# Eight-core adaLN and FFN kernel: the softmax over the experts made before the layers, its weights spread behind the products of x

**Profiler page.** How to read it: one execution, slowest core, us unless ns; L and a number is a source line. 1 busy time by engine, 2 the same in 40 slices (tenths; PEclk the granted TensorE clock), 3 DMA queues, 4 the chain that set the end, 5 groups by cost and what they waited for, 6 DMA issues and landing times.

```text
span 93.3 us, 1929 instructions; the slowest of 8 cores (92.4 to 93.3 us)
## 1 busy us (share of the span) xinstructions
PE 86.3 (93%) x778; PEld 74.4 (80%) x778; DVE 60.5 (65%) x127; ACT 44.9 (48%) x90; POOL 12.4 (13%) x23
## 2 busy tenths in 40 slices
PE   5999999999997979999999999999999999999540
PEld 5999678996996969989899895775677879789430
DVE  0017542802778999999999999978084600874890
ACT  5101246822629798999897539700000236313800
POOL 1009000000040000000000000049895000000000
PEclk9999999999999999999999999999999999999997
DMA  1889999999999998999996000000000000005006
GB/s 11 206 202 266 314 295 341 314 242 214 399 403 323 314 351 283 343 330 365 332 332 258 39 0 7 0 0 0 0 0 0 0 0 7 0 0 220 5 4 221
DMA packets 5728, 16.19 MB, mean 174 GB/s; under 512 B 804, under 2 KB 1576, under 8 KB 5592
## 3 DMA queue, kind: packets, MB, share of 16 engines
q1 hardware_dynamic: 5576, 15.71, 52.4%
q10 hardware_dynamic: 144, 0.36, 1.8%
HBM read 15.02 MB, written 1.05 MB: 172 GB/s over the span
## 4 chain that ended last, share of the span: by engine, by line
issue 37%; DMA 16%; PE 16%; SPq 14%; POOL 9%; DVE 3%; DVEq 1%; ACT 1%; POOLq 0%
DMA pc<-packC 16%; PE ps L908 4%; SPq L288 4%; POOL mixed L351 3%; SPq L295 3%; POOL mixed L353 3%; POOL mixed L355 2%; SPq L306 2%; PE ps L930 2%; SPq L298 2%; PE ps L885 1%; PE ps L961 1%; POOL agg L358 1%; SPq L299 1%; PE ps L887 1%
## 5 line engine op out<-in xcount | busy, mean ns | idle before, releaser
L830 PE MATMUL ps<-xsH,wL 128*128 128x256 f32 x88 | 23.6, 292 | 1.1 <-DVE wL L532 1.1
L831 PE MATMUL ps<-xsH,wH 128*128 128x256 f32 x88 | 22.5, 278 | 0.0
L830 PEld LDWEIGHTS ps<-xsH,wL 128*128 128x128 f32 x88 | 16.5, 188 | 2.5 <-DVE wL L532 1.5
L836 PE MATMUL ps<-xsL,wH 128*128 128x256 f32 x88 | 17.3, 278 | 0.0
L831 PEld LDWEIGHTS ps<-xsH,wH 128*128 128x128 f32 x88 | 16.5, 188 | 0.0
L836 PEld LDWEIGHTS ps<-xsL,wH 128*128 128x128 f32 x88 | 13.4, 188 | 0.0
L749 PE MATMUL ps<-warm 128*128 128x128 bf16 x124 | 10.6, 259 | 1.0 <-POOL warm L332 1.0
L532 DVE TENSOR_TENSOR wL<-wraw,wH 128x1024 fp32r<-128x1024 f32 x9 | 11.0, 1218 | 0.7 <-ACT wH L397 0.7
L749 PEld LDWEIGHTS ps<-warm 128*128 128x128 bf16 x124 | 9.8, 121 | 1.4 <-POOL warm L332 1.0
L439 ACT ACTIVATE flT<-ps 128x512 f32<-128x512 f32 (+1 forms) x5 | 2.5, 509 | 16.1 <-PE ps L908 16.0
L397 ACT ACTIVATE wH<-wraw 128x1024 fp32r<-128x1024 f32 x9 | 9.6, 1063 | 0.0
(11 more groups left out here) (150 smaller groups left out, 135.5 us busy)
## 6 DMA issues: line engine op xcount, KB each, us to landing
wraw<-w SPq DMA_DIRECT2D x10, 512.0 KB, 15.3
w2raw<-w SPq DMA_DIRECT2D x7, 512.0 KB, 19.3
xT<-xT SPq DMA_DIRECT2D x1, 1024.0 KB, 10.9
x<-xn SPq DMA_DIRECT2D x2, 512.0 KB, 18.2
out<-fl SPq DMA_DIRECT2D x3, 256.0 KB, 2.1
pc<-packC SPq DMA_DIRECT2D x1, 596.0 KB, 14.9
xg<-xg SPq DMA_DIRECT2D x2, 264.0 KB, 6.3
xg<-xg SPq DMA_DIRECT2D x4, 132.0 KB, 6.8
```

The lines of the kernel that those rows point to most:

```text
L830: pe.matmul(to, lo, xsH[:, f], start=(f == 0 and m == 0 and not last), stop=False, skip_group_check=True)
L831: pe.matmul(to, hi, xsH[:, f], start=False, stop=False, skip_group_check=True)
L836: ins = pe.matmul(to, wH[:, i % WRING, at:at + P], xsL[:, f], start=False, stop=(last and f == FT - 1), skip_group_check=True)
```

**Old kernel.**

| what | value |
|---|---|
| time, median of 2 runs | 101.9 us (101.71 to 102.09) |
| the profiled execution's own time | 95.06 us |
| its span, slowest of 8 cores | 93.3 us (92.4 to 93.3) |
| granted TensorE clock, by core | 0.982 to 1.0 |
| TensorE (PE) busy | 86.3 us, 93% |
| VectorE (DVE) busy | 60.5 us, 65% |
| ScalarE (ACT) busy | 44.9 us, 48% |
| GpSimd (POOL) busy | 12.4 us, 13% |

**Task.**

```python
# x: (32, 64, 1024); conv, context, bias, then ffn
x = x + ffn(conv(x) + context + bias)           # ffn: silu(w1 y) * (w3 y), then w2, all with LoRA
# second stage, embedding = cond_128 (32, 128)
h = gelu(embedding @ W0 + b0)
h = gelu(h @ W1 + b1)
att = softmax(h @ W2 + b2, axis=-1)             # (32, 8)
agg_w = einsum('bk,koi->boi', att, weight)      # (32, 64, 64)
agg_b = att @ bias_k
flat = einsum('boi,bih->boh', agg_w, x) + agg_b[:, :, None]
scores = softmax(flat @ router_weight.T + router_bias)      # 64 experts, the 8 best are kept
x = x + flat * sum(top8) + top8_dense @ expert_bias
```

**Patch.** The maximum, the exponential, the sum and the division of the softmax over the eight experts move from the end of the layers to the stretch between the first and the second block. The two products that spread the weights move from the midst of `second` to right behind `products`, into other columns of another bank, and their copy `attB` moves with them. The small load of `pick` is issued earlier. ScalarE uses Exp once more ahead of Silu, and keeps the use of Exp behind the layers. GpSimd's mixing gets a wait for the low part of the fourth block of `w2`.

```diff
--- before.py
+++ after.py
@@ -297,6 +297,7 @@
             for e in range(2):
                 sp.dma_start(wraw[:, 0, own_w(e)], w_d[0][:, own_w(e)]).then_inc((in_w_half, in_w[0])[e], 16)
             sp.dma_start(pa[:], packA).then_inc(in_a, 16)
+            sp.dma_start(pick[:], pick_d).then_inc(in_pick, 16)
             load_w(1)
             sp.dma_start(ashT[:], ash_d).then_inc(in_ash, 16)
             sp.dma_start(xT[:], xT_d).then_inc(in_xT, 16)
@@ -307,7 +308,6 @@
             load_w(3)
             sp.dma_start(a2n[:], a2_d).then_inc(in_a2, 16)
             load_w(4)
-            sp.dma_start(pick[:], pick_d).then_inc(in_pick, 16)
             load_w(5)
             sp.dma_start(pc[:], packC).then_inc(in_c, 16)
             for i in range(6, UP):
@@ -362,6 +362,7 @@
             pool.wait_ge(in_c, 16)
             pool.wait_ge(attB_ok, 1)
             pool.wait_ge(zero_agg, 1)
+            pool.wait_ge(w2L_ok, 4)
             for p in range(PAIRS):
                 mixing(p)
 
@@ -473,6 +474,8 @@
             hidden_cond(0)
             split_w(1)
             hidden_cond(1)
+            spark_of(1, ACT.Exp)
+            attention()
             spark_of(2, ACT.Silu)
             act.wait_ge(yT_ps, 1)
             act.activation(yst[:], ps[:, 6, 0:TOK], ACT.Copy).then_inc(yst_ok, 1)
@@ -492,8 +495,7 @@
                     round_w2(i - 4)
                 if i >= 3 and i % 2 == 1:
                     round_h((i - 3) // 2)
-            spark_of(1, ACT.Exp)
-            attention()
+            spark_of(3, ACT.Exp)
             round_h(FULL - 1)
             act.wait_ge(in_eb, 16)
             act.activation(ebH[:], ebn[:], ACT.Copy).then_inc(ebH_ok, 1)
@@ -631,6 +633,14 @@
             split_w(1)
             dve.wait_ge(in_ash, 16)
             dve.tensor_reduce(partA[:], ashT[:, :, PAD:YC:TAPS].rearrange("p t r -> p r t"), AX.X, ALU.add).then_inc(partA_ok, 1)
+            dve.wait_ge(att_ps, 1)
+            dve.tensor_copy(attl[:], ps[0:NS, 4, 8:8 + KEXP]).then_inc(attl_ok, 1)
+            dve.wait_ge(attl_ok, 1)
+            dve.tensor_reduce(atts[:, 0:1], attl[:], AX.X, ALU.max, negate=True).then_inc(att_max, 1)
+            dve.wait_ge(att_exp, 1)
+            dve.reciprocal(atts[:, 2:3], atts[:, 1:2]).then_inc(att_rs, 1)
+            dve.wait_ge(att_rs, 1)
+            dve.tensor_scalar(att[:], att[:], atts[:, 2:3], None, ALU.mult).then_inc(att_ok, 1)
             dve.wait_ge(sumA_ps, 1)
             dve.tensor_copy(sumA[:], ps[:, 5, 32:32 + LR]).then_inc(sumA_ok, 1)
             dve.wait_ge(sumA_ok, 1)
@@ -640,8 +650,8 @@
                 .then_inc(cbz_step, 1)
             dve.wait_ge(cbz_step, 1)
             dve.tensor_scalar(cbz[:], cbz[:], SCALING, None, ALU.mult).then_inc(cbz_ok, 1)
-            dve.wait_ge(att_ps, 1)
-            dve.tensor_copy(attl[:], ps[0:NS, 4, 8:8 + KEXP]).then_inc(attl_ok, 1)
+            dve.wait_ge(attB_ps, 1)
+            dve.tensor_copy(attB[:].rearrange("p n k -> p (n k)"), ps[:, 4, 16:16 + PAIRS * KEXP]).then_inc(attB_ok, 1)
 
             split_w_half(2, 0)
             dve.wait_ge(y_ps, 1)
@@ -685,9 +695,6 @@
                 if i == 5:
                     dve.wait_ge(in_c, 16)
                     dve.tensor_reduce(sumrwP[:], rwT.rearrange("p t e -> p e t"), AX.X, ALU.add).then_inc(sumrwP_ok, 1)
-                if i == 7:
-                    dve.wait_ge(attl_ok, 1)
-                    dve.tensor_reduce(atts[:, 0:1], attl[:], AX.X, ALU.max, negate=True).then_inc(att_max, 1)
                 if i >= 2 and i % 2 == 0:
                     fold_h((i - 2) // 2)
                 if i >= 4 and i % 2 == 0:
@@ -696,14 +703,8 @@
                     split_w2(0)
                     split_w2(1)
             split_w2(2)
-            dve.wait_ge(att_exp, 1)
-            dve.reciprocal(atts[:, 2:3], atts[:, 1:2]).then_inc(att_rs, 1)
-            dve.wait_ge(att_rs, 1)
-            dve.tensor_scalar(att[:], att[:], atts[:, 2:3], None, ALU.mult).then_inc(att_ok, 1)
             split_h(FULL - 1)
             split_w2(3)
-            dve.wait_ge(attB_ps, 1)
-            dve.tensor_copy(attB[:].rearrange("p n k -> p (n k)"), ps[:, 2, 0:PAIRS * KEXP]).then_inc(attB_ok, 1)
             split_w2(4)
             split_w2(FULL)
             dve.wait_ge(z2_ps, 1)
@@ -858,7 +859,7 @@
                 pe.wait_ge(in_pick, 16)
                 pe.wait_ge(att_ok, 1)
                 for p in range(PAIRS):
-                    ins = pe.matmul(ps[:, 2, p * KEXP:(p + 1) * KEXP], pick[:, p, :], att[:], start=True, stop=True)
+                    ins = pe.matmul(ps[:, 4, 16 + p * KEXP:16 + (p + 1) * KEXP], pick[:, p, :], att[:], start=True, stop=True)
                 ins.then_inc(attB_ps, 1)
 
             def router_sums():
@@ -998,10 +999,11 @@
             pe.wait_ge(cb_ok, 1)
             pe.matmul(ps[:, 5, 32:32 + LR], ones[:], partA[:], start=True, stop=True).then_inc(sumA_ps, 1)
             products(range(LT))
+            spread_attention()
             layer(1, 2, False)
             products_by_row()
             layer(1, 3, False)
-            pe.wait_ge(attl_ok, 1)
+            pe.wait_ge(attB_ok, 1)
             pe.wait_ge(sumA_ok, 1)
             pe.wait_ge(wL_half, 2)
             layer(2, 0, False)
@@ -1041,8 +1043,6 @@
             for s in range(FULL - 1):
                 for d in range(ND):
                     second(0, d, range(s, s + 1))
-                if s == 1:
-                    spread_attention()
             z2_units(range(UNITS - 2, UNITS)).then_inc(z2_ps, 1)
             router_sums()
             for d in range(ND):
```

**Outcome.** The kernel now needs 1.1% less time.

| what | before | changed |
|---|---|---|
| time, median of 21 and 24 runs | 101.71 us | 101.2 us |
| ratio, first comparison | | 0.9894, interval 0.9841 to 0.9947 |
| ratio, timed again, 17 and 6 runs | | 0.9927, interval 0.9904 to 0.9949 |
| the profiled execution's own time, beside its span | 95.06 us, 93.3 us | 96.11 us, 94.3 us; again 94.75 us, 93.0 us |
| median span of its 8 cores | 92.85 us | 92.75 us; again 92.40 us |

The plain medians mix executions at a higher and a lower granted clock, so the ratios, which leave the lower ones out, are what is read here. The kernel became faster by about 0.7%, at most 1.6%, which is clear of the noise and well within 2%.

What follows compares the result with a forecast made beforehand. The prediction took TensorE, busy 93% of the span, to bound the kernel where the change acts. Its terms, +0.6 - 0.6 - 0.5, summed to -0.5 us; it took 101.3 us, 80% within 100.6 to 102.2 us.

Steps and rivals of the forecast that it cites:

- The early softmax is free: Between first and second block: the softmax chain fits ScalarE's 3.61 us idle time, weights ready before TensorE finishes x's products.
- The spreading costs 0.6 us at both places: TensorE, behind the products of x and in the second matrix: +0.6 us new, -0.6 us old, so it cancels.
- The mixing starts about 1.2 us earlier: GpSimd: mixing starts about 1.2 us before its old 61.85 us, the fourth low part ending near 60.0 to 60.5 us.
- VectorE's wait of 1.39 us goes: VectorE, at the mixed bias: the 1.39 us wait disappears with the earlier mixing, so the residual is made earlier.
- TensorE loses most of its 0.56 us wait: TensorE, waiting for the residual: most of 0.56 us goes, entered in the sum as -0.5 us.
- The danger named for the slower side: Before the second block: pick's load or the softmax is late for the spreading; TensorE waits a microsecond, slower side 102.9 us.
- The other fear: Load queue: the extra issue holds the weight blocks back, an alternative cause on the slower side, put at 102.9 us.

**Why the prediction was right, and where its terms were off.**

The forecast was 101.3 us, from a sum of -0.5 us (off the 101.9 us known then the sum gives 101.4), by three steps: the early softmax is free, the spreading costs the same at either place, and an earlier mixing frees TensorE of its last wait. Measured were 101.2 us, and a ratio to the kernel before of 0.9894 (0.9841 to 0.9947) and, timed again, 0.9927 (0.9904 to 0.9949). TensorE's stretches add up to -0.59 us, or 0.6% of the profiled time of 95 us. Time and direction came out as forecast; of the steps one term was mis-sized and one wait didn't go, and that 101.2 lies so near 101.3 is in part luck.

**The main cause.** The kernel is bound by TensorE, and TensorE has less to do and to wait for in the second matrix. Two small products that spread the softmax's weights left it there (-0.74 us) and came back behind the products of x (+0.53 us); and the mixing, done earlier against TensorE, took away its wait ahead of the first turned mixes (-0.38 us). With the spreading alone put back, the ratio was 0.9985 (0.9936 to 1.0034), and both parts of the gain and the cost behind the products were gone. With the mixing alone started one low part of `w2` later, the wait ahead of the turned mixes was back (+0.28 us in the stretch from the product with sel to them, 5.36 for 5.08 us). With the two products made once more at the old place and the mixing left early, only the 0.74 us came back.

**The early softmax is free: right.** ScalarE's idle 3.61 us took two table loads of 1.28 us and the exponential, and 1.33 us were left. TensorE did not wait for the weights.

**The spreading costs 0.6 us at both places: mis-sized.** This is the term that was off. The spreading costs 0.53 us behind the products of x and 0.74 us between matmuls of 512 columns. The forecast took the duration of the spreading's own row, 0.61 us, twice; the price is the distance between the starts of the neighbours, with and without it. So the move pays 0.21 us where the forecast had zero. That the cost in the second matrix counts in full was shown apart: the two products made a second time there, with nobody waiting for them, took the ratio from 0.9927 to 1.0018 on the same chip.

**The mixing starts about 1.2 us earlier: nearly right, with a wrong reference.** On core 1 it started only 0.32 us earlier in the trace (61.53 against 61.85 us), since TensorE's first z2 product came 0.69 us later there; from that product on it is 1.01 us earlier. But TensorE no longer runs the spreading behind it and reaches the product with sel 0.74 us sooner, so against the work that the mixing has to meet it starts 0.27 us and ends 0.45 us earlier (4.14 us behind the product with sel before, 3.69 us now). Most of the 1.01 us only keeps the mixing abreast of a TensorE that is itself 0.74 us earlier. The forecast also took VectorE's wait of 0.56 us, the copy of 0.17 us and the division together and let the fourth low part end near 60.0 to 60.5 us without them; of the three only the division (59.11 to 59.44 us, 0.33 us) stands ahead of that low part, the wait and the copy stand between it and the mixing, so the end worked out from these rows is 60.65 us.

**VectorE's wait of 1.39 us goes: missed.** It fell to 0.90 us. VectorE, which follows the product with sel, came to it earlier by TensorE's 0.74 us, so only the 0.45 us by which the mixing gained on that product came off, with 0.05 us by which VectorE's subtraction before the wait ran longer beside GpSimd (1.27 for 1.22 us). That wait was also not the measure of the gain: with GpSimd's new wait taken out, so that the mixing started some 33 us sooner, VectorE waited 0.00 us, and TensorE's stretch ahead of the turned mixes stayed at 5.08 us.

**TensorE loses most of its 0.56 us wait: right in kind, a little large.** The stretch from the product with sel to the first turned mix became 0.28 us shorter, and the turned mixes ran 0.10 us shorter, 0.38 us in all against the 0.5 us forecast. The 0.56 us were the idle time of the weight loads, of which a part is ordinary pace. The two errors of size, 0.21 us too little for the spreading and 0.12 us too much here, nearly cancel, which is luck.

**The danger named for the slower side was the real one.** The forecast said that the small load of pick might not be there in time. With that load alone left in its old place TensorE waited up to 3.9 us, the granted clock fell to half for 6 us behind that wait, and the kernel was 7.2% slower (6.5% to 7.8%) than the kernel before. That is near 7 us, where the forecast gave this way 1 us. The issue order is a part of the change that carries it. The other fear, that the extra issue in the load queue holds the weight blocks back, didn't come true: the layers took 33.12 us in both kernels.

**What stays open.** The first comparison gave 1.06% and the second 0.73%, and the trace bears 0.6%. The 0.6% lies in both intervals. What the first may have beyond 0.6% isn't in the traces; they leave only the part ahead of the products of x for it, where the landing of the loads differs by 1 to 2 us from core to core and from run to run. The earlier mixing's share of the gain is shown by the stretches and not by the time: with the mixing started one low part later the ratio was 0.9948 (0.9907 to 0.999), an interval that reaches into both of the changed kernel's.

**What to carry to other kernels.**

Price a small job on the bounding engine by the starts of its neighbours with and without it, at both places: its own row said 0.61 us at either place, and it cost 0.74 us at one and 0.53 us at the other. Before a consumer is moved forward, ask of each of its inputs when it is issued: 4 KB issued at 12 instead of 6 us left the kernel 7% slower than before the change, and a third of what TensorE lost came behind the wait, through the clock that had fallen. An earlier start on GpSimd is worth its time only until the bounding engine no longer waits, and it is paid for if it runs beside VectorE on the path: the same mixing cost TensorE nothing behind the layers and 1.8 us in their midst.

**What the runs showed of the hardware.**

- GpSimd and VectorE slow each other, and which kind of operand VectorE reads decides whether they do. Beside the mixing, VectorE's sum of two SBUF tiles took 1.23 and not 0.69 us, another 0.69 and not 0.43 us, and a scalar_tensor_tensor of 1,024 columns 2.08 and not 1.27 us, while a product with one input in PSUM kept 0.74 us for its two. GpSimd's own halving step took 1.59 and not 0.73 us. It isn't always both: beside GpSimd's first step VectorE's subtraction of two SBUF tiles of 1,024 columns kept its 1.2 us, and GpSimd's step took 1.88 and not 1.06 us. The Trainium skill, "SBUF — State Buffer", section "Who interferes with whom", says that a VectorE instruction with two SBUF inputs contends with a GpSimd instruction that reads SBUF, and that one with at most one SBUF input, outside VectorE's 2-port modes, does not; the traces agree.
- A 4 KB load in a full queue landed some 14 us after its issue, nearly as late as the 512 KB weight blocks beside it (15.8 us at the median, same core).
- Behind a wait of 3.7 us TensorE's granted clock was at half until about 33 us, 6 us after the wait had ended. The layers took 1.9 us longer in the median of the cores; they took 34.6 us on core 0, where the clock was back at full from 32 us on, and 36.5 us on core 5, where it was at half until 35 us.
